# VectorE's gate products spread one by one over the steps of a feed-forward layer

## What was changed

The helper `gate_half` is split into `gate_memory` (gate + 1, times memory) and `gate_value` (gate - 1, times v). In the eight tiles the pairs at m = 1 and m = 2 become: memory half 0 at m = 0, value half 0 at m = 1, memory half 1 at m = 2, value half 1 at m = 4. `gate_weights` goes from m = 4 to m = 6, the first two normalisations of the next sample from m = 5 to m = 7; they stand there behind `low` (6) and ahead of `low` (7). No operation is added or removed.

```diff
--- before.py
+++ after.py
@@ -227,9 +227,10 @@
 
         T2_AT = 6
         QSUM_AT = 0
-        XN_AT, XN_TILES = 5, 2
+        XN_AT, XN_TILES = 7, 2
+        GATE_AT = (1, 2, 4)
         WIDEN_AT = 6
-        GW_AT = 4
+        GW_AT = 6
 
         WU_AT, WP_AT, LN_AT = 2, 5, 2
         WEIGHT_BANKS = QUARTERS + (4, 5)
@@ -705,15 +706,21 @@
                 dve.tensor_scalar(seed[:, :], q_ms[:, :].bitcast(i32), 1, -1, ALU.logical_shift_right,
                                   ALU.bitwise_xor).then_inc(seed_ok, 1)
 
-            def gate_half(b, h):
+            def gate_memory(b, h):
 
                 if h == 0:
                     dve.wait_ge(proj_read, b * NM + 8)
                     dve.wait_ge(v_at, b * V_AT + 6 * NC)
                 dve.scalar_tensor_tensor(memory[:, h], gate[:, h], 1.0, memory[:, h], ALU.add,
                                          ALU.mult).then_inc(gated_ok, 1)
+
+            def gate_value(h):
                 dve.scalar_tensor_tensor(gv[:, h], gate[:, h], 1.0, v_t[:, h], ALU.subtract,
                                          ALU.mult).then_inc(gated_ok, 1)
+
+            def gate_half(b, h):
+                gate_memory(b, h)
+                gate_value(h)
 
             def query_scale(b):
                 dve.wait_ge(proj_read, b * NM + NM)
@@ -858,8 +865,13 @@
                     hidden(f, m)
                     if m == 0 and b is not None:
                         query_seed(b)
-                    if 1 <= m <= NC and b is not None:
-                        gate_half(b, m - 1)
+                        gate_memory(b, 0)
+                    if m in GATE_AT and b is not None:
+                        n = 1 + GATE_AT.index(m)
+                        if n == 2:
+                            gate_memory(b, 1)
+                        else:
+                            gate_value(n // 2)
                     if m == GW_AT and b is not None:
                         gate_weights(b)
                     if first and m == 0:
```

## The program it belongs to

```python
# attention part, per sample
q, k, v, a, g = split(h @ w_in.T)
q = q * rsqrt(mean(q * q over the head) + eps)
k = tanh(k); a = clip(sigmoid(a + 2.0), 0.6, 0.9995)
memory = scan over tokens, in chunks of 64, of a and k * v
gate = sigmoid(g)
y = gate * (q * memory) + (1.0 - gate) * v
x = x + ga * (y @ w_out.T)
# feed-forward part, per sample
h = layernorm(x) * (1 + cb) + sb
gate_, up = split(h @ ternary(w_gate_up).T)
hidden = silu(gate_) * up
x = x + gb * (rms_norm(hidden) @ ternary(w_proj).T)
```

## Where the time went without the edit

| | before |
|---|---|
| median of three runs | 442.1 us |
| profiled execution, time / span | 443.58 us / 441.1 us |
| granted TensorE clock, mean | 0.961 of full speed |
| TensorE (matmul) busy | 392.0 us, 89% |
| VectorE busy | 377.0 us, 85% |
| ScalarE busy | 229.1 us, 52% |
| GpSimd busy | 111.4 us, 25% |
| chain that ended last: TensorE / VectorE | 59% / 25% |

### Profiler output for the unedited kernel

How to read it: one execution, slowest core, us unless ns; L and a number is a source line. 1 busy time by engine, 2 the same in 40 slices (tenths; PEclk the granted TensorE clock), 3 DMA queues, 4 the chain that set the end, 5 groups by cost and what they waited for, 6 DMA issues and landing times.

```text
span 441.1 us, 6877 instructions
## 1 busy us (share of the span) xinstructions
PE 392.0 (89%) x2309; PEld 243.5 (55%) x2309; DVE 377.0 (85%) x823; ACT 229.1 (52%) x367; POOL 111.4 (25%) x162
## 2 busy tenths in 40 slices
PE   2897367875999999999999999999999999999997
PEld 0534243441694548553865477446855585547656
DVE  3989999799888898889888998799878977798874
ACT  1688634554525772386427651755267624770460
POOL 1031803034022231305040604050313212140300
PEclk9899559699899999999999999999999999999999
DMA  8992020000001000100010001000010001000011
GB/s 270 373 311 97 0 96 2 1 0 0 1 2 48 1 0 1 48 0 0 0 48 0 0 0 48 0 0 0 0 48 0 0 1 50 0 0 1 3 46 48
DMA packets 13554, 17.02 MB, mean 39 GB/s; under 512 B 457, under 2 KB 12257, under 8 KB 13281
## 3 DMA queue, kind: packets, MB, share of 16 engines
q1 hardware_dynamic: 13536, 16.80, 11.4%
HBM read 12.59 MB, written 4.21 MB: 38 GB/s over the span
## 4 chain that ended last, share of the span: by engine, by line
PE 59%; DVE 25%; issue 9%; ACT 3%; DMA 1%; POOL 1%; POOLq 0%; SPq 0%; DVEq 0%; ACTq 0%
PE ring L1086 18%; PE ring L1133 14%; PE rows L1149 10%; PE ring L1116 5%; PE ring L1142 5%; PE turn L1055 3%; DVE wraw L757 3%; PE rows L1096 2%; DVE hidden_all L764 2%; DVE gsum L835 2%; DVE stats L643 1%; DMA recur<-in_L_attn_w_in_dram 1%; PE turn L1106 1%; ACT hidden_all L500 1%; DVE recur L715 1%
## 5 line engine op out<-in xcount | busy, mean ns | idle before, releaser
L1133 PE MATMUL ring<-ffn_in,wguT 128*128 128x512 f16 x512 | 117.4, 383 | 12.1 <-DVE wraw L757 10.3
L1133 PEld LDWEIGHTS ring<-ffn_in,wguT 128*128 128x128 bf16 x512 | 49.1, 99 | 75.4 <-ACT wraw L494 11.8
L1086 PE MATMUL ring<-h_hi,win_hi 128*128 128x512 f16 x160 | 61.6, 385 | 1.1 <-DVE h_lo L674 1.0
L1086 PE MATMUL ring<-h_lo,win_hi 128*128 128x512 f16 x160 | 61.4, 384 | 0.0
L1086 PE MATMUL ring<-h_hi,win_lo 128*128 128x512 f16 x160 | 61.4, 384 | 0.0
L494 ACT ACTIVATE wraw<-ring,now_f 128x512 f32<-128x512 f32 x64 | 43.9, 686 | 28.0 <-PE ring L1133 28.0
L757 DVE SCALAR_TENSOR_TENSOR wraw<-ring,now_f,wraw 128x512 f32<-128x512 f32 x64 | 47.4, 741 | 10.5 <-PE ring L1133 9.4
L1149 PE MATMUL rows<-wprojT,hidden_all 128*128 128x256 bf16 x480 | 56.3, 273 | 0.0
L1149 PEld LDWEIGHTS rows<-wprojT,hidden_all 128*128 128x128 f16 x480 | 46.4, 98 | 7.3 <-DVE hidden_all L764 2.2
L500 ACT ACTIVATE hidden_all<-wraw 128x512 f16<-128x512 f32 x64 | 40.0, 625 | 12.8 <-DVE wraw L757 12.8
L764 DVE TENSOR_TENSOR hidden_all<-wraw,hidden_all 128x512 f16<-128x512 f32 x64 | 44.8, 700 | 0.9
(11 more groups left out here) (175 smaller groups left out, 664.1 us busy)
## 6 DMA issues: line engine op xcount, KB each, us to landing
x_all<-in_L_attn_x_dram SPq DMA_DIRECT2D x8, 512.0 KB, 10.1
out_dram<-x_all SPq DMA_DIRECT2D x7, 512.0 KB, 2.9
wraw<-in_L_ffn_w_gate_up_dram SPq DMA_DIRECT2D x1, 2048.0 KB, 14.1
gates<-gate_rows_dram SPq DMA_DIRECT2D x2, 1024.0 KB, 5.0
ffn_in<-in_L_wmod_dram SPq DMA_DIRECT2D x3, 512.0 KB, 8.7
recur<-in_L_attn_w_in_dram SPq DMA_DIRECT2D x1, 1280.0 KB, 6.4
wraw<-in_L_ffn_w_proj_dram SPq DMA_DIRECT2D x1, 1024.0 KB, 16.0
wprojT<-in_L_attn_w_out_dram SPq DMA_DIRECT2D x1, 256.0 KB, 9.5
```

The lines of the kernel that those rows point to most:

```text
L1086: mm = pe.matmul(ring[n % 4][:, :], w, r[:, h, :], start=(k == 0), stop=(k == 5))
L1133: mm = pe.matmul(ring[2 * ((m + 1) % 2) + which][:, :], wguT[:, h, at:at + P], r[:, h, :], start=(k == 0), stop=(k == 3))
```

## On the chip

New time over old: 0.9878, so faster.

| | before | after |
|---|---|---|
| median of six runs each | 441.49 us (438.77 to 442.6) | 435.55 us (434.8 to 437.78) |
| ratio | | 0.9878, 95% interval 0.9849 to 0.9907 |
| profiled execution, time / span | 443.58 / 441.1 us | 435.59 / 433.9 us |
| VectorE busy / TensorE busy | 377.0 / 392.0 us | 375.4 / 389.3 us |

The kernel is 1.2% faster. The forecast said faster, but 438.2 us with a range from 436.9: the gain was 5.9 us between the medians, where 4.0 us had been expected. It also counted from 442.1 us, the median of three runs of the kernel before; that of six is 441.49 us, so 0.6 us of the distance between 438.2 and 435.55 us is the starting point.

The account below looks back on a forecast made before the run. TensorE and VectorE were taken to share the limit. Five looped samples at 0.6 us (3.0 us), the last 1.0 us and the first 0 made 4.0 us of 442.1; forecast 438.2 us, range 436.9 to 440.3.

Parts of the forecast that it names:

- the starting point: Whole kernel before the change: the forecast took its 4.0 us off 442.1 us, a median of three runs.
- the last sample: Last attention sample, which has no normalisations at that place: forecast to gain 1.0 us.
- tile-by-tile account: Eight first-layer tiles: all hidden tiles in time, products end 1.3 us earlier, but that is not the gain.
- wait for the last low part: TensorE behind the products: its wait grows from 0.3 to about 1.0 us, the low part coming 0.6 us earlier.
- The step that failed: Looped samples: with the gap filled, VectorE's chain only 0.6 us shorter each, 3.0 us over five.
- dense behind the gap: VectorE before the change: idle only in the 0.87 us gap, all else dense until the last low part.
- The first sample: First feed-forward sample: bound by weight preparation on VectorE, so forecast to gain 0.
- The fear of the forecast: Gate product delays second hidden tile; weight product and normalisation delay last low part: 0.3 us a sample lost, about 444 us.

## Looking back

### Why the prediction missed: the gain was larger

**Main cause of the measured gain.** In the samples of the loop two chains ended almost together behind the eight tiles of the first feed-forward layer: VectorE's work without a pause, and TensorE's products with their waits for the third and fourth hidden tile. TensorE's, with ScalarE's silu and high part behind it, was the longer by about 0.3 us: VectorE idled 0.14 us ahead of the last hidden tile and 0.19 us ahead of the last low part. The change shortens both. One gate product goes into a time in which VectorE idled (0.87 us before, 0.27 us after), and with it out of the way the hidden tiles are ready when TensorE needs them. Each looped sample takes 45.69 us in place of 46.57 us; five of them give 4.4 us, the last sample 1.3 us, together 5.7 of the 5.9 us between the medians. With the new order everywhere but in the first feed-forward sample the kernel took 435.68 us, as with the whole change (435.55 us).

**Both chains are needed, as the forecast's tile-by-tile account had it.** With the gap filled by the weight product and the pairs left whole, the looped sample took 46.56 us, as before (46.57 us): nothing gained. With the gate products spread and the gap left empty, no product waited for a hidden tile any more, and only 0.45 of the 0.88 us came. With just the first gate product moved into the gap, 0.73 us came. So "TensorE waits less" was not the measure of the gain. The forecast said so and was right: products ended about 1.4 us earlier relative to the query's seed (the next matmuls start 11.13 us behind it, 12.50 us before), and TensorE gave part of it back in a wait for the last low part. That wait grew from 0.29 to 0.77 us at the weight load (0.49 us at the matmul); the forecast had it grow from 0.3 to 1.0 us, because it had the low part come 0.6 us earlier, and it came 0.88 us earlier.

**The step that failed: with the gap filled, VectorE's chain was to be only 0.6 us shorter a looped sample; it was 0.88 us shorter (14.53 to 13.65 us from the second hidden tile to the query scale).** Most of that error is the price of one gate product, sized at 0.60 us and worth 0.73 us. The 0.60 us is the distance from the start of the first product of a pair to the start of the next operation. But GpSimd works on the query's scale at that time, and the operation directly behind a gate product then takes 0.10 to 0.13 us longer: both have their two inputs in SBUF. In the kernel before (L715 is the gate product, L764 the low part, L757 the hidden tile), the second product of a pair and the low part behind it show it, with GpSimd's own operations beside them:

```profile
199.11 0.81 POOL L336 TENSOR_TENSOR q_rs<-q_rs,nt_a 128x64 f32<-128x64 f32 x1
199.66 0.81 DVE L715 SCALAR_TENSOR_TENSOR recur<-gate,v_t 128x512 f32<-128x512 f32 x1
...
200.39 0.78 DVE L764 TENSOR_TENSOR hidden_all<-wraw,hidden_all 128x512 f16<-128x512 f32 x1
201.09 0.74 DVE L757 SCALAR_TENSOR_TENSOR wraw<-ring,now_f,wraw 128x512 f32<-128x512 f32 x1
...
204.44 0.68 DVE L764 TENSOR_TENSOR hidden_all<-wraw,hidden_all 128x512 f16<-128x512 f32 x1
204.48 0.81 POOL L336 TENSOR_TENSOR q_rs<-q_rs,nt_a 128x64 f32<-128x64 f32 x1
205.04 0.73 DVE L757 SCALAR_TENSOR_TENSOR wraw<-ring,now_f,wraw 128x512 f32<-128x512 f32 x1
```

From 199.66 to 200.39 is 0.73 us and from there to 201.09 is 0.70 us. The low part at 204.44, which stands directly behind a hidden tile, costs 0.60 us though GpSimd works; in a row such as gate, gate, low the second and the third pay. With two pairs a sample, four gate products and the two low parts behind them took 2 x (0.60 + 0.73 + 0.70) = 4.06 us; after the change the three gate products that remain behind the gap, each with its low part, took 0.60 + 0.70, 0.60 + 0.73 and 0.60 + 0.70, 3.93 us, of which 0.60 us is a low part that stood elsewhere before. The difference is 0.73 us. The product in the gap has its stretch covered by idle time.

**A second, smaller term was left out: idle time too short for the eye.** The forecast called VectorE dense behind the gap. It was not: the last hidden tile started 0.74 us behind the start of a low part that costs 0.60 us (0.14 us of idle time, until ScalarE's silu ended, 209.50 + 0.68 = 210.18; the silu stood behind ScalarE's widening of the query's scale, which takes 1.05 us), and the last two low parts took 1.39 us where two take 1.20 us (0.19 us, until ScalarE's high part ended, 211.00 + 0.63 = 211.63). After the change the normalisation stands between the last two low parts and fills that wait; a wait of 0.18 us at the seventh hidden tile is new. Net 0.33 - 0.18 = 0.15 us. With 0.73 us this makes the measured 0.88 us. With weight product and normalisation left in their old places the looped sample took 45.80 us, so moving them brought only 0.11 us.

**The starting point** is the rest. The forecast took 4.0 us off a median of three runs, 442.1 us (which gives 438.1, not 438.2 us); over six runs the kernel before takes 441.49 us. Of the 2.65 us between 438.2 and 435.55 us, 1.4 us are the five looped samples, 0.3 us the last and 0.6 us this; what is left is within the spread of the runs.

**The last sample** was put at 1.0 us and gave 1.3 us, from last seed to end (57.49 to 56.20 us). From its second hidden tile to the query scale VectorE needed 398.53 - 384.66 = 13.87 us before and 391.29 - 378.75 = 12.54 us after: 0.73 us of it is the gate product, the other 0.6 us are VectorE's idle time among the last hidden tiles and low parts, 0.98 us before (0.56 us of it ahead of the last hidden tile, for ScalarE's silu) and 0.37 us after. With weight product and normalisation in their old places the last sample gave 0.94 us (56.55 us). The new order in the last sample alone was not tried.

**The first sample** was put at 0, and that is about right for the time: with the new order there alone the kernel took 441.24 us against 441.21 us (ratio 0.9965 to 1.0007). The two profiles compared differ there by 1.26 us, but about 1.0 us of it is TensorE's clock, which was halved for 3.4 us in one of them: with the old order and a whole clock the same stretch took 54.93 us, 0.3 us above the new order's 54.65 us.

**The fear of the forecast** was that the first gate product would overrun the gap and that the late weight product and normalisation would delay the last low part. Neither came: 0.27 us of the gap were left over, and the last low part came 0.88 us earlier.

### What to carry to other kernels

Where two engines feed each other through a few buffers, follow both chains to the point where they meet: filling one engine's idle time gave nothing (46.56 us a sample) while the other's waits stood, and removing the other's waits alone gave half. To price an operation that moves, compare its whole block with it and without it, from the start of the block's first operation to the start of whatever follows the block: a single distance of 0.60 us hid 0.13 us that fell on its neighbour, and over six samples that, with the small waits, was most of the error. Rows that merge two operations (1.47 us for two of 0.68 us) can hide a wait between them.

### What the runs showed of the hardware

VectorE and GpSimd slow each other when both work from SBUF, and VectorE is slowed only where two such operations of its own follow each other directly. VectorE's gate products, low parts and weight products have both inputs in SBUF and the same shape. From 150 us on, in four traces (before, after, the products spread with the gap empty, the gate products moved alone), they took 0.67 to 0.69 us wherever GpSimd was idle, and also where GpSimd worked but the operation stood directly behind one with at most one input in SBUF; only where GpSimd worked and the operation directly followed another with both inputs in SBUF did they take 0.77 to 0.81 us. GpSimd's operations on 64 columns took 0.62 to 0.82 us where such a VectorE operation ran beside them and 0.29 to 0.32 us elsewhere. `hidden`, which reads one input from PSUM, took 0.72 to 0.75 us throughout. The Trainium skill, "SBUF — State Buffer", section "Who interferes with whom", says that a VectorE instruction with two SBUF inputs contends with a GpSimd instruction that reads SBUF, and one with at most one such input, outside the 2-port modes, does not; the trace agrees, with these numbers. Where the last gate product came after GpSimd had finished (the products spread, the gap empty), it and the low part behind it took 0.67 and 0.68 us. No run moved GpSimd's work by itself.

TensorE's granted clock fell from 2.4 to 1.2 GHz for about 3.4 us in the first feed-forward sample in four of eight traces. In the kernel before TensorE had stood idle for 2.60 and then 1.67 us before it fell; with one product moved it fell near the end of the 2.60 us wait itself, with the weight product in the gap 0.7 us behind a wait of 2.63 us, and with the products spread and the gap empty behind waits of 1.90 and 2.28 us. With a wait of 2.6 us for the third hidden tile three of four traces show the fall, with 1.9 us one of four: too few to say what decides it. It fell at another place each time. Where TensorE was waiting for VectorE's weight preparation anyway (105.5 to 108.8 us, one product moved) the stretch still took 54.92 us; where it hit products that were needed (111.9 to 115.3 us, kernel before) it took 55.91 us. The Trainium skill, "TensorE: Matmul & The Clock Gate", section "What's actually happening", describes a free-running activity monitor, so that the moment of a switch depends on where the work falls in it; that identical waits here ended with and without a fall agrees with that, but no run tried it by itself. One microsecond of a difference between two single profiles can be this.
